# Recurrence layer, second image: the denominators of first visits move from TensorE to VectorE

## The edit

In the second pair (`i == pairs - 1`) the first visits have both fractions formed by one VectorE operation over `ratio[:, :, 0:2, :]`; TensorE forms none there. ScalarE's logarithm then reads SBUF in place of PSUM and waits for the semaphore `fraction`. The counts of `frac_made` follow, and two waits of later units on it fall away in those units. The first pair and all second visits are as before.

```diff
     def fractions_made(i, u, which):
-        return i * folds(UNITS) + folds(u) + which + 1
+        return i * folds(UNITS) + (folds(u) if i < pairs - 1 else 2 * seconds(u)) + which + 1
+
+    def by_tensor(i, u):
+        return second(u) or i < pairs - 1
...
             def exps(i, u):
-                if u >= 3:
+                if u >= 3 and by_tensor(i, u - 3):
                     act.wait_ge(frac_made, fractions_made(i, u - 3, second(u - 3)))
...
             def invert(i, u):
                 below = ratio[:, u % 2, 0, :]
-                act.wait_ge(frac_made, fractions_made(i, u, 0))
-                if u >= 2:
-                    act.wait_ge(folded, i * folds(UNITS) + folds(u - 2) + 1)
-                act.activation(below, frac_ps[:, 0, :], ACT.Ln).then_inc(inverse, 1)
+                if by_tensor(i, u):
+                    act.wait_ge(frac_made, fractions_made(i, u, 0))
+                    if u >= 2:
+                        act.wait_ge(folded, i * folds(UNITS) + folds(u - 2) + 1)
+                    act.activation(below, frac_ps[:, 0, :], ACT.Ln).then_inc(inverse, 1)
+                else:
+                    act.wait_ge(fraction, i * BLOCKS + firsts(u) + 1)
+                    act.activation(below, below, ACT.Ln).then_inc(inverse, 1)
...
                    if before is not None and v < FINAL_UNITS:
                        final(before, v)
-                    fractions(i, v)
+                    if by_tensor(i, v):
+                        fractions(i, v)
...
             def own_carry(i, u):
-                if u >= 3:
+                if u >= 3 and by_tensor(i, u - 3):
                     dve.wait_ge(frac_made, fractions_made(i, u - 3, second(u - 3)))
...
             def past_scan(i, u, which):
-                if u >= 2 and (which == 0 or second(u - 2)):
+                if u >= 2 and (which == 0 and by_tensor(i, u - 2) or second(u - 2)):
                     dve.wait_ge(frac_made, fractions_made(i, u - 2, which))
...
             def fractions(i, u):
                 dve.wait_ge(sums, i * 4 * UNITS + 4 * u + 4)
-                dve.scalar_tensor_tensor(out=ratio[:, u % 2, 1, :], in0=past[:, d, 1, :], scalar=col[:, PAST, t:t + 1],
-                                         in1=own[:, u % 3, 1, BODY[d]], op0=ALU.mult, op1=ALU.add).then_inc(fraction, 1)
+                parts = slice(1, 2) if by_tensor(i, u) else slice(0, 2)
+                dve.scalar_tensor_tensor(out=ratio[:, u % 2, parts, :], in0=past[:, d, parts, :], scalar=col[:, PAST, t:t + 1],
+                                         in1=own[:, u % 3, parts, BODY[d]], op0=ALU.mult, op1=ALU.add).then_inc(fraction, 1)
```

## The computation

```python
def step(carry, kv_t):
    p, q, o = carry
    kt, vt = kv_t
    no = jnp.maximum(o, u + kt)
    A = jnp.exp(o - no)
    Bw = jnp.exp(u + kt - no)
    y = (A * p + Bw * vt) / (A * q + Bw)
    no2 = jnp.maximum(w + o, kt)
    A2 = jnp.exp(w + o - no2)
    B2 = jnp.exp(kt - no2)
    return ((A2 * p + B2 * vt, A2 * q + B2, no2), y)
...
x_fwd = wkv_scan(real_w, u, k, v)
x_bwd = jnp.flip(wkv_scan(real_w, u, jnp.flip(k, 1), jnp.flip(v, 1)), 1)
x_bi = 0.5 * (x_fwd + x_bwd)
h = jax.nn.sigmoid(r) * x_bi
mu = jnp.mean(h, axis=-1, keepdims=True)
var = jnp.var(h, axis=-1, keepdims=True)
h = (h - mu) * jax.lax.rsqrt(var + LN_EPS) * ln_g + ln_b
out = jnp.einsum('btc,dc->btd', h, Wo)
```

## Baseline

| | |
|---|---|
| time, median of 3 runs | 2579.18 us (2579.17 to 2581.6) |
| profiled execution, its time | 2578.78 us |
| its span, slowest core | 2577.0 us (cores 2560.2 to 2577.0) |
| PE busy (matmuls) | 2160.0 us, 84% |
| DVE busy | 2027.6 us, 79% |
| ACT busy | 1645.1 us, 64% |
| mean granted clock of that core | 0.926 |

### Its profile

How to read it: one execution, slowest core, us unless ns; L and a number is a source line. 1 busy time by engine, 2 the same in 40 slices (tenths; PEclk the granted TensorE clock), 3 DMA queues, 4 the chain that set the end, 5 groups by cost and what they waited for, 6 DMA issues and landing times. The chain is left out here.

```text
span 2577.0 us, 64453 instructions; the slowest of 8 cores (2560.2 to 2577.0 us)
## 1 busy us (share of the span) xinstructions
PE 2160.0 (84%) x26828; PEld 1492.9 (58%) x26828; DVE 2027.6 (79%) x4439; ACT 1645.1 (64%) x2505; POOL 399.9 (16%) x915
## 2 busy tenths in 40 slices
PE   3899999999999999766766588988999988866766
PEld 2799999999999965456644332333332332256644
DVE  5999989999898735655576599999999998664565
ACT  4999999999999812125523376776776776424523
POOL 2444444444444300000000000000000000000000
PEclk9999999999999989978778799999999999988768
DMA  8777767777777543173042200104112214762042
GB/s 277 241 236 241 239 234 238 237 237 237 236 240 236 173 140 131 62 214 99 35 138 74 76 9 25 53 13 135 37 65 78 83 48 166 246 202 100 15 158 99
DMA packets 112114, 373.71 MB, mean 145 GB/s; under 512 B 10064, under 2 KB 23120, under 8 KB 107856
## 3 DMA queue, kind: packets, MB, share of 16 engines
q1 hardware_dynamic: 104912, 357.01, 42.0%
q10 hardware_dynamic: 6912, 12.59, 1.3%
HBM read 306.21 MB, written 63.36 MB: 143 GB/s over the span
## 5 line engine op out<-in xcount | busy, mean ns | idle before, releaser
L274 ACT ACTIVATE stat_patches<-stat_patches,stat_shift,stat_rstd 128x384 f32<-128x384 f32 x1024 | 638.0, 695 | 82.6 <-POOL stat_shift L260 81.9
L413 DVE BATCH_NORM_STATS2 stat_raw<-stat_patches 64x6 f32<-64x384 f32 x1024 | 489.3, 535 | 23.4 <-DMA stat_patches<-patches 23.3
L303 PE MATMUL stat_conv_ps<-stat_patches,held 128*64 128x64 f32 x12288 | 414.3, 224 | 8.4 <-ACT stat_patches L274 5.0
L303 PEld LDWEIGHTS stat_conv_ps<-stat_patches,held 128*64 128x64 f32 x12288 | 384.6, 139 | 13.9 <-ACT stat_patches L274 5.9
L320 PE MATMUL stat_gram_ps<-stat_y 128*128 128x129 f32 x2048 | 296.7, 287 | 0.0
L320 PEld LDWEIGHTS stat_gram_ps<-stat_y 128*128 128x128 f32 x2048 | 247.8, 191 | 17.5 <-issue 0.2
L280 ACT ACTIVATE stat_y<-stat_conv_ps 128x384 f32<-128x384 f32 x256 | 217.5, 850 | 4.1 <-PE stat_conv_ps L303 3.9
L447 DVE COPY stat_y<-stat_conv_ps 128x384 f32<-128x384 f32 x256 | 210.9, 824 | 7.3 <-PE stat_conv_ps L303 7.3
L1775 DVE TENSOR_TENSOR_SCAN wkv_past<-wkv_own,wkv_past,wkv_gap 128x512 f32<-128x512 f32 x168 | 214.8, 1278 | 0.0
L258 POOL TENSOR_TENSOR stat_rstd<-stat_var,stat_half 128x8 f32<-128x8 f32 x128 | 212.9, 1663 | 10.7
L1677 PE MATMUL wkv_frac_ps<-wkv_past,wkv_past_diag 128*128 128x512 f32 x288 | 166.0, 660 | 57.3 <-DVE wkv_past L1775 57.1
(11 more groups left out here) (278 smaller groups left out, 4191.9 us busy)
## 6 DMA issues: line engine op xcount, KB each, us to landing
stat_patches<-patches SPq DMA_DIRECT2D x256, 768.0 KB, 4.5
held<-after SPq DMA_DIRECT2D x20, 768.0 KB, 9.2
held<-after SPq DMA_DIRECT2D x5, 3072.0 KB, 15.1
f_again<-after SPq DMA_DIRECT2D x16, 768.0 KB, 5.4
after<-wkv_h ACTq DMA_DIRECT2D x48, 256.0 KB, 2.0
wkv_h_again<-after SPq DMA_DIRECT2D x16, 768.0 KB, 7.0
held<-L_toeplitz SPq DMA_DIRECT2D x1, 6144.0 KB, 23.6
held<-x SPq DMA_DIRECT2D x3, 2048.0 KB, 16.9
```

The lines of the kernel that those rows point to most:

```text
L274: ins = act.activation(at, at, ACT.Relu, bias=shift[:, n // 2 % 2, k:k + 1], scale=rstd[:, n // 2 % 2, k:k + 1])
L303: ins = pe.matmul(conv_ps[64 * image:64 * image + 64, b % BANKS, PATCHES * c:PATCHES * (c + 1)], toeplitz[:, CHUNK * (s % CHUNKS) + GROUP ...
L413: ins = dve.bn_stats(raw[:, s % 2, image * JOBS + g, :], patches[0:64, s % BUFFERS, image, GROUP * g:GROUP * (g + 1), :].rearrange("p c n ...
```

## On the chip

The kernel needs nearly the same time, 0.37% more.

The kernel takes 2588.8 us (2586.65 to 2590.44, 5 runs) against 2579.18 us (2575.77 to 2581.6, 5 runs). The ratio is 1.0037 with a 95% interval of 1.0022 to 1.0052: slower by 9.6 us, with 5.7 to 13.4 us as the interval. In some executions of these kernels one half of the cores ran at a lower granted clock and some per cent longer; all times compared here are of the other executions. In the profiled executions the slowest core went from 2577.0 to 2587.0 us, the median of the eight cores from 2567.1 to 2579.3 us.

What follows compares the result with a forecast made beforehand. The prediction took VectorE to set the pace of the second pair's recurrence. It summed 2579.2 + 12.5 (added columns) - 0.4 (TensorE wait) = 2591.3 us and forecast 2591.0 us, range 2584 to 2597 us.

Steps and rivals of the forecast that it cites:

- VectorE sets the pace although TensorE shows 50.00 us busy in 50: Second pair's recurrence: VectorE, busy 49.09 of 50 us, hardly waits for TensorE (0.4 us), so added work moves the layer's end.
- The size of the added term: VectorE's first-visit operation in the second pair: 512 more columns cost about 0.52 us, 24 times, 12.5 us; upper bound 18 us.
- What comes back: Second pair's recurrence: relieving TensorE returns at most 0.4 us, VectorE's only wait for it between 1800 and 2160 us.
- ScalarE's logarithm now depends on VectorE, and nothing was added for it: Second pair's first visits: the division needing the logarithm's result stands behind three more operations and a scan, so nothing added.
- Taking work from TensorE gives back little, and costs nothing: Second pair's first visits: TensorE loses 2.1 us a visit, 51 us in all, off the critical path; at most 0.4 us returns.
- The way to the other side, by a higher clock in the last layer: Last layer: clock rising from 0.83 to 1.0 would save up to 17 us, giving 2574 us; chance of faster by over 0.2%: 0.05.

## Afterwards

### Why the prediction was right, and which steps were off

The main cause of the measured outcome, 2588.8 us against 2579.2 us: VectorE is the engine that sets the pace of the second pair's recurrence, and the change gives it 24 times 512 more columns. Its operation went from 0.75 to 1.29 us, 24 x 0.54 = 13.0 us, and the stretch grew from 389.2 to 401.0 us. With that VectorE work added and TensorE's denominators kept as well, the three tiles took 124.6, 137.5 and 138.5 us, the same as with the change (124.6, 137.5, 138.9) and not those of before (121.4, 133.0, 134.6). With neither engine forming the denominators the first two took 120.6 and 132.5 us. (Three tiles make the stretch; all are medians of the eight cores of one execution.)

- **VectorE sets the pace although TensorE shows 50.00 us busy in 50.** Right. In one window both looked full (49.09 against 50.00 us), and it was the list of VectorE's waits, 0.4 us for TensorE in 360 us, that told which one mattered. Over the whole stretch the busy times say it too: VectorE 375.3 us and TensorE 346.9 us of 389.1 on core 0. The list of 360 us left out the ends: on the slowest core VectorE waited another 1.8 us for TensorE near the end of the stretch. A relieved TensorE alone shortened two tiles by 0.8 and 0.5 us; 0.54 us more per first visit on VectorE lengthened all three by 3.2, 4.5 and 4.3 us.
- **The size of the added term.** Estimated at 0.52 us an operation from a product of 512 columns and a copy of 2; measured 0.54 us (1287 less 743 ns), so 13.0 and not 12.5 us. Per column that is 1.06 ns; by the starts of operations that follow each other it is 0.53 us, or 1.04 ns a column. The Trainium skill, "Vector Engine (DVE) Microarchitecture Reference", section 5.2, "Measured stream behaviour on trn2", gives 1.0417 ns a column and about 75 ns an instruction. The trace agrees on the first. Splitting the operation in two cost 0.13 us each time (1.42 against 1.29 us), more than the page's fixed part; here the measurement counts.
- **What comes back.** The forecast took at most 0.4 us off. This term missed: the 0.4 us, VectorE's wait for TensorE, did not go but grew to 3.2 us in the same stretch, and other waits shrank. The recurrence gave back 1.2 us (13.0 against 11.8), and not through less TensorE work: the kernel with TensorE's work kept gave back the same or more (400.6 us). Some 0.7 us of it is less idle time of VectorE (core 0: 13.8 to 13.1 us), the rest mostly that the added 0.54 us takes the engine for 0.53. The waits shifted: for ScalarE's copies in the first tile from 3.4 to 2.1 us, for TensorE at the head of the second from 0.4 to 2.7 us, with other waits there gone, so that this tile's idle time grew by just 0.4 us (4.75 to 5.13 us on core 0). A sum with single waits taken as fixed is off by such an amount.
- **ScalarE's logarithm now depends on VectorE, and nothing was added for it.** Right: with the change VectorE sat idle before none of the 48 divisions of first visits (in the kernel before, for 1.1 us ahead of two of them), and in the visit that was followed the inverse was ready 3.4 us ahead of its use. Between the operation and the division stand two copies of a carry, two scans and two products or differences, more than the prediction counted. With the change in both pairs it held in the first pair too, where first visits came 6.33 us apart and then 6.86 us, the added columns and nothing else.
- **Taking work from TensorE gives back little, and costs nothing.** The first half is right. The second was not considered, and held only for the second pair. With the change in both pairs the first pair's recurrence grew by 17.3 us, some 13 us of columns and 4.2 us of new waits. They lie where second visits begin: TensorE had been idle for 8.3 to 10.1 us (0 to 2.1 us before), was granted the lower clock, and its first matmul took 1.2 us in place of 0.7. In the last tile of the second pair the change alone does the same on a smaller scale (idle for 6.3 to 7.0 us, 2.6 before), and VectorE did not wait behind it.
- **The way to the other side, by a higher clock in the last layer.** It did not come: the granted clock of the last layer was 0.802 before and 0.803 after, medians of the eight cores. What moved was the clock of the relieved stretch itself, and down, from 0.978 to 0.931. Over all runs and cores it was 0.928 before, 0.927 with TensorE's work kept, 0.920 with the change, 0.921 with neither engine at work on the denominators, and 0.912 with the change in both pairs. The chance given to this way was small.
- **The whole.** Forecast 2591.0 us, 11.8 us over 2579.2; measured 2588.8 us, 9.6 us over, with 5.7 to 13.4 us as the interval. The stretch itself grew by 11.8 us and the median core's span by 12.2 us, the slowest core's by 10.0 us. That 11.8 is met to the digit is luck: the sum was 12.1 us, from a term 0.2 to 0.5 us too small and a return of 0.4 us where the trace shows some 0.7. The remaining 2 us lie with which core is slowest and with the last layer (311.6 and 309.1 us as medians of one execution each, cores up to 7 us apart); they are within the interval and were not resolved.

### What to carry to other kernels

Where two engines both look full in a window, read the waits of each for the other, over the whole stretch and not a part of it: the one that hardly waits is the one whose work is the time. An operation moved onto it cost its full busy time here, however much the other was relieved, and in the first pair 4 us more, in waits at the place where the relieved engine came back at the lower clock. Price a wider operation by its added columns, with the difference of two shapes in the trace. Then check the stretch and not the kernel: a stretch between two marks of the program repeats to 0.1 us on most cores, where the time of the slowest core moves by several us. The distance of two operations without a wait between them repeats to 0.01 us.

### What the runs showed of the hardware that was not expected

In these kernels the granted clock goes down when TensorE is given less to do, and it does so in the stretch that is relieved. In the second pair's recurrence, as medians of the eight cores, TensorE was busy for 348.5 us at a clock of 0.978 before, 350.4 us at 0.976 with both engines at work on the denominators, 322.6 us at 0.931 after, and 317.2 us at 0.941 with neither. In the first pair it was 278.5 us at 0.960 before, and 252.8 us at 0.887 with the change in both pairs. The last layer, from the end of the last statistics operation, is the same before and after (core 0):

```profile
2257.30:2568.30 311.00, 209.76 (x2806) 174.51 (x2806) 177.21 (x244) 118.96 (x134) 13.36 (x6) 0.81 0.34 116
```

```profile
2264.60:2573.40 308.80, 209.37 (x2806) 174.81 (x2806) 175.47 (x245) 119.18 (x134) 13.11 (x6) 0.82 0.34 117
```

A value below 1.00 over such a stretch is a mix of the two levels, 2.4 and 1.2 GHz. The removed matmuls did not all show as freed time: 96 of about 0.53 us, 51 us, were taken out, and TensorE's busy time in the stretch fell by 26 us. The lower clock is at least part of the reason: two matmuls of 512 columns took 1.02 to 1.12 us at full clock and 2.04 us at half. VectorE did not feel the clock: in the first 60 us of the last tile it was busy for 59.34 us on core 0 both before, at 1.00, and after, at 0.93.

What it can cost is seen, in order of time and in no run of its own, with the change in both pairs. TensorE, idle for 8.3 to 10.1 us at the end of the first visits, begins the second ones at the lower level with a matmul of 1.2 us in place of 0.7, and the engines behind it wait. The Trainium skill, "TensorE: Matmul & The Clock Gate", "What's actually happening", says that the throttled state is the default and activity releases it; these runs agree.
